# Layer normalisations: centring ahead of the variances, 64-column variance tiles, a shorter inverse root, and rotary tables built later

**Profiler page.** How to read it: one execution, slowest core, us unless ns; L and a number is a source line. 1 busy time by engine, 2 the same in 40 slices (tenths; PEclk the granted TensorE clock), 3 DMA queues, 4 the chain that set the end, 5 groups by cost and what they waited for, 6 DMA issues and landing times. The chain is left out here.

```text
span 4237.0 us, 141654 instructions
## 1 busy us (share of the span) xinstructions
PE 3878.6 (92%) x52427; PEld 2319.2 (55%) x52427; DVE 3539.0 (84%) x11449; ACT 3373.8 (80%) x10657; POOL 3447.1 (81%) x4293
## 2 busy tenths in 40 slices
PE   6888799999999999999767999999999999986686
PEld 2333356666666666666453666666666666653464
DVE  6999788898898898899376898898898898964646
ACT  6888489999999999999414999999999999982122
POOL 3999799999999999999297999999999999962314
PEclk8999899999999999999888999999999999997788
DMA  1000101111111111111002111111111111110000
GB/s 29 1 1 1 47 25 25 50 32 30 50 27 45 37 35 42 30 35 29 15 0 55 32 28 43 36 42 32 42 38 31 49 30 33 35 25 3 6 3 10
DMA packets 78612, 122.77 MB, mean 29 GB/s; under 512 B 26024, under 2 KB 47204, under 8 KB 77924
## 3 DMA queue, kind: packets, MB, share of 16 engines
q1 hardware_dynamic: 77924, 113.71, 10.4%
HBM read 35.56 MB, written 1.05 MB: 9 GB/s over the span
## 5 line engine op out<-in xcount | busy, mean ns | idle before, releaser
L1083 POOL TENSOR_TENSOR local_qk<-local_qk,local_rb 128x512 f32<-128x512 f32 x768 | 980.8, 1283 | 123.8 <-DVE local_rb L1495 123.6
L1375 ACT ACTIVATE local_pr<-local_tb,local_nmax 128x96 f32<-128x96 f32 x3072 | 1002.4, 370 | 83.3 <-DVE local_nmax L1511 81.8
L1186 PE MATMUL local_pj<-local_wqkv,local_xs 128*64 128x512 f32 x3072 | 806.0, 615 | 36.3 <-DVE local_rb L1495 18.9
L1089 POOL TENSOR_TENSOR local_qk<-local_qk,local_rinv 128x512 f32<-128x512 f32 x768 | 781.7, 1045 | 7.5
L1511 DVE CUSTOM_DVE_ANT_0 local_tb<-local_tb,local_mask 128x96 f32<-128x96 f32 x3072 | 692.4, 287 | 49.5 <-PE local_tb L1211 46.6
L1375 ACT ACTIVATION_READ_ACCUMULATOR local_pr<-local_tb,local_nmax 128x1 f32 x3072 | 725.7, 236 | 0.0
L1110 POOL TENSOR_TENSOR local_pr<-local_pr,local_rsum 128x384 f32<-128x384 f32 x768 | 620.7, 831 | 36.0 <-DVE local_rsum L1517 36.0
L1492 DVE TENSOR_TENSOR local_qk<-local_pj,local_rope 128x512 f32<-128x512 f32 x768 | 524.8, 683 | 106.2 <-ACT local_sq L1358 84.4
L1358 ACT ACTIVATE local_sq<-local_pj 128x512 f32<-128x512 f32 x768 | 463.7, 633 | 91.1 <-PE local_pj L1186 49.0
L1502 DVE TENSOR_REDUCE local_ss<-local_sq 128x8 f32<-128x512 f32 x768 | 503.6, 667 | 32.6 <-ACT local_sq L1358 32.5
L1495 DVE TENSOR_TENSOR local_rb<-local_pj,local_rope 128x512 f32<-128x512 f32 x768 | 521.6, 679 | 0.0
(11 more groups left out here) (422 smaller groups left out, 7485.7 us busy)
## 6 DMA issues: line engine op xcount, KB each, us to landing
local_v<-local_v SPq DMA_DIRECT2D x288, 256.0 KB, 3.8
local_wqkv<-L_ffn_Wqkv_dram SPq DMA_DIRECT2D x72, 256.0 KB, 2.7
local_wo<-L_ffn_Wo_dram SPq DMA_DIRECT2D x12, 512.0 KB, 4.1
local_w<-L_ffn_W_dram SPq DMA_DIRECT2D x12, 341.0 KB, 4.6
mamba_parts<-mamba_in_low SPq DMA_DIRECT2D x24, 64.0 KB, 2.0
local_w<-L_ffn_W_dram SPq DMA_DIRECT2D x12, 128.0 KB
y_dram<-store_xtok SPq DMA_DIRECT2D x4, 256.0 KB, 2.9
local_oT<-rope_dram SPq DMA_DIRECT2D x2, 256.0 KB, 2.7
```

What stands on the lines that cost most here:

```text
L1083: nc.gpsimd.tensor_tensor(qk[:, u, :], qk[:, u, :], rb[:, u % 2, :], ALU.add).then_inc(s["summed"], 1)
L1089: nc.gpsimd.tensor_tensor(heads8(qk[:, u, :]), heads8(qk[:, u, :]), r, ALU.mult).then_inc(s["scaled"], 1)
L1186: ins = nc.tensor.matmul(bank[own, :], xs[:, par, u // 4 * P + own.start:u // 4 * P + own.stop], wqkv[:, dep % 2, u % 4 * BANK:(u % 4 + 1) ...
L1375: ins = nc.scalar.activation(pr[:, (NU * c + k) % PR_RING, i, WIN:WIN + KW], scores[:, i * KW:(i + 1) * KW], ACT.Exp, scale=-1.0, bias=nma ...
```

**Old kernel.**

| what | value |
|---|---|
| median of 3 runs | 4237.53 us (4237.33 to 4241.5) |
| profiled execution | 4238.84 us, its span 4237.0 us |
| mean granted TensorE clock | 0.958 |
| busy share of PE, DVE, ACT, POOL | 92%, 84%, 80%, 81% |

**Computes.**

```python
def _layernorm(x, axis=-1, eps=1e-05):
    m = jnp.mean(x, axis=axis, keepdims=True)
    v = jnp.var(x, axis=axis, keepdims=True)
    return (x - m) / jnp.sqrt(v + eps)
...
x = x + _L0_attn_a_ref(_layernorm(x), ...)   # selective scan
x = x + _L0_ffn_ref(_layernorm(x), ...)      # windowed transformer, 6 layers
x = x + _L0_attn_b_ref(_layernorm(x), ...)   # dense attention
x = x + _L0_ffn_ref(_layernorm(x), ...)      # windowed transformer again
x = x + _L1_attn_a_ref(_layernorm(x), ...)   # linear attention
x = x + _L1_ffn_ref(_layernorm(x), ...)
x = x + _L1_attn_b_ref(_layernorm(x), ...)   # attention over heads
x = x + _L1_ffn_ref(_layernorm(x), ...)
...
# inside _L0_ffn_ref, for each of 6 layers:
q = l2norm(q) * qs
k = l2norm(k) * ksc
q = q * cos * scale + rotate_half(q) * sin * scale
k = k * cos * inv + rotate_half(k) * sin * inv
```

**Change tried.** Four things. All four centring products are issued ahead of the first variance, and a variance tile of 128 columns is computed as two of 64 columns, each into its own half of the partitions. The inverse root has eight steps, a third-order step and one Newton step; its sign is negative, which the copy of z makes good with a scale of -1. The warming products after the variances are four, where there were eight. In the windowed transformer, GpSimd builds rotary table 0 only after the root's last step, tables 1 and 2 after turn 2 of the pipeline, table 3 after turn 3, and 4 and 5 after turn 4.

```diff
--- before.py
+++ after.py
@@ -180,20 +180,30 @@
 
 
 SEED = float(0x5F3759DF)
-ROOT_STEPS = 10
-
-
-def inverse_root(nc, dve, sem, done, x, y, t):
-
-    nc.vector.tensor_scalar(y[0].bitcast(U32), x.bitcast(U32), -0.5, SEED, ALU.mult, ALU.add).then_inc(sem, 1)
-    for i in range(3):
-        old, new = y[i % 2], y[(i + 1) % 2]
-        dve.wait_ge(sem, done + 3 * i + 1)
-        nc.vector.scalar_tensor_tensor(t[0], old, -0.5, old, ALU.mult, ALU.mult).then_inc(sem, 1)
-        dve.wait_ge(sem, done + 3 * i + 2)
-        nc.vector.tensor_tensor(t[1], t[0], x, ALU.mult).then_inc(sem, 1)
-        dve.wait_ge(sem, done + 3 * i + 3)
-        nc.vector.scalar_tensor_tensor(new, t[1], 1.5, old, ALU.add, ALU.mult).then_inc(sem, 1)
+ROOT_STEPS = 8
+SMALL = 0.1875
+SMALL_SEED = 1577244204.0
+HALF = P // 2
+COLUMNS = (slice(0, HALF), slice(HALF, P))
+
+
+def inverse_root(nc, dve, sem, done, x, seed, y, t):
+
+    nc.vector.tensor_scalar(seed.bitcast(U32), x.bitcast(U32), -0.5, SMALL_SEED, ALU.mult, ALU.add).then_inc(sem, 1)
+    dve.wait_ge(sem, done + 1)
+    nc.vector.scalar_tensor_tensor(t[0], seed, 1.0 / SMALL ** 2, seed, ALU.mult, ALU.mult).then_inc(sem, 1)
+    dve.wait_ge(sem, done + 2)
+    nc.vector.tensor_tensor(t[1], t[0], x, ALU.mult).then_inc(sem, 1)
+    dve.wait_ge(sem, done + 3)
+    nc.vector.scalar_tensor_tensor(t[0], t[1], -10.0 / 3.0, t[1], ALU.add, ALU.mult).then_inc(sem, 1)
+    dve.wait_ge(sem, done + 4)
+    nc.vector.scalar_tensor_tensor(y, t[0], 5.0, seed, ALU.add, ALU.mult).then_inc(sem, 1)
+    dve.wait_ge(sem, done + 5)
+    nc.vector.scalar_tensor_tensor(t[0], y, (0.375 / SMALL) ** 2, y, ALU.mult, ALU.mult).then_inc(sem, 1)
+    dve.wait_ge(sem, done + 6)
+    nc.vector.tensor_tensor(t[1], t[0], x, ALU.mult).then_inc(sem, 1)
+    dve.wait_ge(sem, done + 7)
+    nc.vector.scalar_tensor_tensor(y, t[1], -3.0, y, ALU.add, ALU.mult).then_inc(sem, 1)
 
 
 def pool_root_step(nc, step, x, y, t):
@@ -218,7 +228,7 @@
         nc.tensor.matmul(bank, net.identb[:, :], view(net.identb[:, :], [[0, BANK // P], [1, P]]), start=True, stop=True)
 
 
-def normalise(net, tag, prefetch, beside_pool=None, beside_dve=None):
+def normalise(net, tag, prefetch, beside_pool=None, beside_dve=None, late_pool=None):
 
 
 
@@ -232,7 +242,8 @@
         GAP = P // NC
         sq = m.sb("sq", [P, T])
         var = m.sb("var", [P, NC, NT])
-        root = [m.sb(f"root{i}", [P, P]) for i in range(2)]
+        seed = m.sb("seed", [P, NC, NT])
+        root = m.sb("root", [P, P])
         tmp = [m.sb(f"tmp{i}", [P, NC, NT]) for i in range(2)]
         rootT = m.sb("rootT", [P, P])
         p_cen = m.ps("p_cen", [P, NC, BANK])
@@ -252,12 +263,14 @@
 
         @block.gpsimd
         def _(pool):
-            for r in root:
-                nc.gpsimd.memset(r[:, :], 0.0).then_inc(cleared, 1)
+            nc.gpsimd.memset(root[:, :], 0.0).then_inc(cleared, 1)
             for sem in net.past:
                 pool.sem_clear(sem)
             if beside_pool:
                 beside_pool(pool)
+            if late_pool:
+                pool.wait_ge(roots, 1 + ROOT_STEPS)
+                late_pool(pool)
 
         @block.tensor
         def _(pe):
@@ -268,19 +281,19 @@
                 pe.wait_ge(squared, q + 1)
                 for j in range(NT):
                     t, at = NT * q + j, GAP * q + j
-                    ins = nc.tensor.matmul(p_var[:, at:at + 1], sq[:, t * P:(t + 1) * P], net.mean[:, :], start=True, stop=True)
+                    for own in COLUMNS:
+                        ins = nc.tensor.matmul(p_var[own, at:at + 1], sq[:, t * P + own.start:t * P + own.stop], net.mean[:, :], start=True, stop=True,
+                                               skip_group_check=True)
                 return ins
 
-            centre(0)
-            centre(1)
             for q in range(NC):
-                if q + 2 < NC:
-                    centre(q + 2)
+                centre(q)
+            for q in range(NC):
                 ins = variance(q)
             ins.then_inc(summed, 1)
-            warm(nc, net, p_idle, 8)
+            warm(nc, net, p_idle, 4)
             pe.wait_ge(roots, 1 + ROOT_STEPS)
-            nc.tensor.transpose(p_rootT, root[1][:, :], net.ident[:, :]).then_inc(turned, 1)
+            nc.tensor.transpose(p_rootT, root[:, :], net.ident[:, :]).then_inc(turned, 1)
             pe.wait_ge(copied, 1)
             for pair in ((0, 1), (2, 3)):
                 for j in range(NT):
@@ -295,7 +308,7 @@
                 act.wait_ge(centred, q + 1)
                 nc.scalar.activation(part(sq, q), p_cen[:, q, :], ACT.Square).then_inc(squared, 1)
             for q in range(NC):
-                nc.scalar.activation(part(z, q), p_cen[:, q, :], ACT.Copy)
+                nc.scalar.activation(part(z, q), p_cen[:, q, :], ACT.Copy, scale=-1.0)
             act.wait_ge(turned, 1)
             nc.scalar.activation(rootT[:, :], p_rootT, ACT.Copy).then_inc(copied, 1)
 
@@ -305,9 +318,9 @@
                 beside_dve(dve)
             dve.wait_ge(summed, 1)
             nc.vector.tensor_scalar(var[:, :, :], by_tile(p_var), LN_EPS, None, ALU.add).then_inc(roots, 1)
-            dve.wait_ge(cleared, 2)
+            dve.wait_ge(cleared, 1)
             dve.wait_ge(roots, 1)
-            inverse_root(nc, dve, roots, 1, var[:, :, :], [by_tile(r[:, :]) for r in root], [t[:, :, :] for t in tmp])
+            inverse_root(nc, dve, roots, 1, var[:, :, :], seed[:, :, :], by_tile(root[:, :]), [t[:, :, :] for t in tmp])
             dve.wait_ge(copied, 1)
             for q in range(NC):
                 dve.wait_ge(spread, q // 2 + 1)
@@ -806,8 +819,6 @@
 PROJ = QK_UNITS + V_UNITS
 
 
-HALF = P // 2
-COLUMNS = (slice(0, HALF), slice(HALF, P))
 QB = 64
 KW = QB + WIN
 PAIRS = HEADS // 2
@@ -906,7 +917,7 @@
         pr = m.sb("pr", [P, PR_RING, 4, P])
         xs2 = m.sb("xs2", [P, L])
         deviation = m.sb("deviation", [P, 2])
-        EARLY_ROPES = 3
+        ROPES_AFTER = {2: (1, 2), 3: (3,), 4: (4, 5)}
 
         def scaled_rope(k):
             for which in range(2):
@@ -932,9 +943,10 @@
             pool.wait_ge(s["consts"], done)
             nc.gpsimd.affine_select(out=mask[0:QB, 0, :], in_=mask[0:QB, 0, :], compare_op=ALU.is_ge, fill=NEG,
                                     base=-WIN, pattern=[[1, KW]], channel_multiplier=0).then_inc(s["consts"], 1)
+
+        def prepare_ropes(pool):
             pool.wait_ge(s["const_in"], 16 * 3)
-            for k in range(EARLY_ROPES):
-                scaled_rope(k)
+            scaled_rope(0)
 
         def prepare_margins(dve):
             for i in range(2):
@@ -946,7 +958,7 @@
             nc.vector.memset(kT[:, :, :, 0:WIN], 0.0)
             nc.vector.memset(pr[:, :, :, 0:WIN], 0.0).then_inc(s["pad_ok"], 1)
 
-        normalise(net, tag, prefetch, prepare_masks, prepare_margins)
+        normalise(net, tag, prefetch, prepare_masks, prepare_margins, prepare_ropes)
 
 
         sq = m.sb("sq", [P, 2, BANK])
@@ -1151,9 +1163,8 @@
                 run(add_parts, 3, 5)
 
             def other_ropes(n):
-                if n == 0:
-                    for k in range(EARLY_ROPES, DEPTH):
-                        scaled_rope(k)
+                for k in ROPES_AFTER.get(n, ()):
+                    scaled_rope(k)
 
             pipeline(pool, iteration, other_ropes)
```

**Outcome.** The kernel needs nearly the same time, 0.25% less.

The changed kernel took 4228.06 us (median of 10 runs, 4224.56 to 4232.52) against 4238.4 us before (10 runs, 4233.65 to 4242.01). The ratio is 0.9975, with a 95% interval of 0.9967 to 0.9983. The profiled execution has a span of 4228.3 us, where the one before had 4237.0 us.

A forecast was written before the change was run, and what follows sets the result against it. Each of eight normalisations was taken as a serial chain between sublayers, with TensorE bounding the front of the first. Terms of -13 - 4 + 1 + 6 = -10 us gave 4227 us, range 4216 to 4238.

The forecast's parts named there:

- The variances end 1.2 us earlier: In each normalisation, 64 records at 0.035 to 0.06 us end the variances at 17.6 to 19.2 instead of 19.05; 1.2 us off.
- The root loses two steps, 0.4 us: In each normalisation's inverse root, steps follow every 0.21 us, and two fewer take off 0.4 us.
- These two terms hold for all eight normalisations: Shorter variances and root, 1.6 us together, were counted in each of eight normalisations: 13 us.
- Holding the tables back from the root: In both windowed transformers, eight root steps at 0.21 replace ten at 0.41 us: 2 us each, 4 us in all.
- The moved tables cost 3 us in each ramp: In both transformers' ramps, tables 3, 4 and 5 stand ahead of the first two q/k roots: 3 us each, 6 us.
- The warming products end before the root and are off the chain: After the variances, warming products end before the root does and delay nothing on the normalisation's chain.
- four instead of eight cost about 1 us: Fewer warming products after the variances may cost about 1 us of slower clock in all.

**Why the prediction was right in its total and wrong in several of its steps.**

The forecast was 10 us faster, and the kernel became 10.3 us faster (4228.06 against 4238.4 us). The main cause is the width of the variance tiles: with 128 columns put back alone, the kernel took 4247.49 us, 19.4 us more than with 64 (15.6 us more where both have eight warming products). Some 6 to 8 us of what the change gains it loses by the moved rotary tables: the kernel before with only the tables moved took 4246.51 us, 7.8 us more, and the changed kernel with the tables put back took 4221.94 us, 6.1 us less by medians and 4 by ratios.

- **The variances end 1.2 us earlier, by a record cost taken from other 64-column products.** Right in its way; the gain was 1.5 us. A record of 128 columns cost 0.114 us, one of 64 cost 0.032 us, and in seven of the eight normalisations the variances end 5.63 us after centring starts, where the kernel before had 7.13 in six. (In the first of the profiled execution centring itself took 5.46 us, not 3.67, and they ended at 7.42.) The Trainium skill, on the page TensorE: Matmul & The Clock Gate, section LDWEIGHTS (loading the stationary operand), lets a load's time scale with the columns; by that rule 64 records of 64 columns, one after another, would cost as much as 32 of 128. The trace shows 28% of the cost for half the columns, because the loads go in pairs: two start 7 ns apart and a pair takes 58 ns, 51% of a 128-column record's 0.114 us. So a load's time does halve with the columns, and two loads at a time give the rest. The page TensorEngine Tiling (Array Packing), section Key Properties, says that different tiles can load and multiply in parallel; the trace agrees, if a pair is the two column halves. It doesn't name the columns, but loads of 128 columns, which leave no second half, never started together. No run loads 64-column weights into one half only, and the 64-column products from which the price was taken also write the two halves in turn: a record that can't be paired is not priced here.
- **The root loses two steps, 0.4 us.** Right: from the seed's start to the last step's end it took 2.05 us before and 1.63 us after, at the same 0.21 us a step.
- **These two terms hold for all eight normalisations.** Wrong for the two ahead of the transformers. They end with SyncE, which issues the transformer's loads for 16.7 us. There z, the stream with the root multiplied in, was ready at 13.0 us after centring starts and the next block began at 17.1 and 16.9 us, against 17.6 and 17.3 before: 0.9 us gained in the two together, not 3.2. With thirteen of SyncE's load issues moved out of that block it began at 13.4 and 13.3 us, and the kernel took 4223.8 us.
- **Holding the tables back from the root is worth 2 us in each transformer, 4 us in all.** The mechanism was read rightly: a root step beside GpSimd's table products took 0.38 us and took 0.17 us without them. The term was worth nothing, because the same SyncE issues already ended the block later. With the tables back beside the shorter root, the root ended 1.0 us later and the next blocks still began 16.7 and 17.1 us after centring. The Trainium skill's GPSIMD Engine Reference, section Key points, names contention with VectorE instructions that have two SBUF inputs; the trace agrees, with 0.38 against 0.17 us.
- **The moved tables cost 3 us in each ramp,** the first turns of each transformer's pipeline. Right in its mechanism, and the size is within what was measured. A table is four products at 0.41 us from start to start, 1.65 us, not the 1.8 us of the forecast; tables 4 and 5, 3.3 us together, stand directly ahead of the second sequence's q/k root on a GpSimd that isn't idle, and table 3 ahead of the first. That root starts 4.3 us later. In the kernel before with the tables alone moved the transformers then run 3.3 and 5.0 us behind, unchanged over 48 sequences. Where 6 us were charged, the two comparisons give 7.8 and 6.1 us, the second one 4 by ratios.
- **The warming products end before the root and are off the chain; four instead of eight cost about 1 us.** The first half was wrong in two of the eight normalisations of the kernel before: ahead of the first feed-forward and of the attention over heads the eight products ran at granted clocks of 0.53 and 0.50 for 3.46 and 3.57 us, and the transpose started 0.79 and 0.86 us after the root was ready. With four, in the changed kernel, it never waited. The cost of four is larger in single normalisations: TensorE idled 1.05 us before the transpose, and the 32 products that spread the root took 3.1 us in four of the eight; with eight they took 1.72 us in all eight, and z was ready 0.9 us earlier where the spreads had taken 3.1. The total with eight, 4227.19 us, can't be told from the changed kernel's, so the 1 us is neither confirmed nor refuted. The Trainium skill's page TensorE: Matmul & The Clock Gate, section What's actually happening, tells of a half clock after idleness; ahead of the dense attention the trace agrees, with 1.05 us of idleness before a spread of 3.10 us at a granted clock of 0.51, and 0.19 us before one of 1.72 us at 1.00. But idleness isn't all of it: ahead of the attention over heads TensorE in the kernel before fell to the lower clock 6.3 us after centring began, busy without a gap since then, and the last 24 variance records took 3.40 us instead of 2.73. In the changed kernel the same four warming products were followed there by a spread of 2.0 us, so the fall comes at different points of different normalisations.

The sum came out because errors cancel, and that is luck. For the tables the forecast was a net loss of 2 us (6 us in the ramps less 4 us at the root); the loss was some 6 to 8 us, since the 4 us weren't there to gain. For everything else the forecast was 12 us; with the tables put back the kernel gained 16.8 us by medians (4221.94 against 4238.74 us). By place: the two normalisations ahead of the transformers gave 0.9 us where 7.2 us were charged, and the six others gave 11.1 us where 9.6 were, though not 1.6 us each: from 0.6 us longer in the first to 4.4 us shorter ahead of the attention over heads, where the variances (2.2 us), the root (0.4 us), the transpose's wait (0.8 us) and a spread at the higher clock (1.1 us) all became shorter.

The 19.4 us that the tile width makes are also more than the 1.5 us in each of six normalisations, 9 us. In the one profile of each kernel, 13.3 us of the difference lie in the six normalisations and about 7 us in the bodies of the sublayers behind them. TensorE was at 1.2 GHz for 345 us in the changed kernel, for 356 us before and for 380 us with 128-column tiles, and the dense attention's body, whose code the change leaves alone, took 123.5, 127.0 and 126.8 us in these three. The clock is a part of that: its stretch at 1.2 GHz reached 5.3 us into that body in the changed kernel and 7.9 us in the kernel before, which at half speed is at most 1.3 of the 3.5 us between them. The rest isn't traced, and how these parts fall in other executions wasn't measured.

**What to carry to other kernels.**

Before a shorter chain is priced in every place where it occurs, look at what ends each block: an engine that only issues loads can be the last one, and then the gain stops at its slack. Here a product whose moving operand is one column was priced by its weight load; split its weights into two column halves, issued in turn. Work moved off a short block belongs where its engine is idle, and in a pipeline with a lag that is the turns before the first item arrives; directly behind them it shifts every later turn.

**What the runs showed of the hardware that was not expected.**

Halving the columns of a weight tile and filling the two halves in turn cut a record from 0.114 to 0.032 us, to 28%, so that twice as many records took a little over half the time: the loads start in pairs 7 ns apart, and a pair takes 58 ns. Warming products can cost what they are to save: at 1.2 GHz eight of them took 3.57 us and held a transpose back by 0.86 us in the kernel before, and by 1.27 us in the changed kernel with 128-column tiles and eight warming products, while at 2.4 GHz eight ended before the root and kept the spreads at 1.72 us. The lower clock also came without idleness just ahead of it: in the kernel before, ahead of the attention over heads, TensorE had been busy without a gap for the 6.3 us from the start of centring, and 24 back-to-back records with one moving column then took 3.40 us, where those ahead of the selective scan took 2.73.
